# GpSimd's product of a scan with C in two instructions of 512 columns, the first behind the first scan only

**Profiler page.** One profiled execution on the slowest core, in us unless ns is written; L12 is line 12 of the kernel. 1 busy time (PEld: TensorE's weight loads), 2 busy tenths in 40 slices (PEclk: granted clock), 3 DMA queues, 4 the chain that ended last, 5 costly groups with the idle time before them and its releaser, 6 DMA issues.

```text
span 22332.4 us, 308099 instructions
## 1 busy us (share of the span) xinstructions
PE 15688.3 (70%) x79038; PEld 5844.5 (26%) x79038; DVE 15462.7 (69%) x13830; ACT 12745.8 (57%) x17547; POOL 14584.1 (65%) x7856
## 2 busy tenths in 40 slices
PE   7887878787878785666666666666666666666666
PEld 5261626353444431111111111111111111111111
DVE  3323232333223236999999999999999999999999
ACT  4655555555555564555555555555555555555555
POOL 0202021211112125999999999999999999999999
PEclk9998989898989896767777777777677776767767
DMA  0303021212112123455555545555555555555554
GB/s 24 69 17 74 21 68 27 61 35 53 43 43 51 37 59 131 165 165 163 167 163 162 166 162 166 164 163 166 162 165 165 163 167 163 164 165 164 166 164 155
DMA packets 838841, 2651.19 MB, mean 119 GB/s; under 512 B 172440, under 2 KB 208544, under 8 KB 828832
## 3 DMA queue, kind: packets, MB, share of 16 engines
q1 hardware_dynamic: 771488, 2599.19, 37.6%
q0 software_dynamic: 65536, 33.78, 0.8%
HBM read 2296.23 MB, written 50.59 MB: 105 GB/s over the span
## 4 chain that ended last, share of the span: by engine, by line
DVE 22%; issue 20%; POOL 12%; ACT 4%; DVEq 2%; PE 1%; POOLq 0%; DMA 0%; ACTq 0%; SPq 0%
DVE hs L1597 16%; POOL hc L1546 8%; DVE drive L1586 6%; POOL drive L1555 3%; ACT PSM L1343 1%; ACT L1343 1%; PE PSM L1194 1%; POOL dtx L1565 1%; DVEq L1596 1%; PE PSM L1177 0%; ACT L1451 0%; DVE ta L1620 0%; DVEq L1594 0%; ACT L1422 0%; ACT wm L1454 0%
## 5 line engine op out<-in xcount | busy, mean ns | idle before, releaser
L1597 DVE TENSOR_TENSOR_SCAN hs<-PSM,carry,drive 128x512 f32<-128x512 f32 x8208 | 9927.3, 1262 | 603.7 <-ACT PSM L1343 400.3
L1546 POOL TENSOR_TENSOR hc<-hs,cb 128x1024 f32<-128x1024 f32 x4104 | 9569.2, 2358 | 490.8 <-DVE hs L1597 438.4
L1177 PE MATMUL PSM<-hc,ident_m 64*64 64x512 f32 x32808 | 6414.9, 867 | 4626.8 <-POOL hc L1546 4612.2
L1343 ACT ACTIVATE PSM<-dt_,a_neg 128x512 f32<-128x512 f32 x8208 | 5565.3, 687 | 4062.6 <-DVE hs L1597 3952.9
L1177 PEld LDWEIGHTS PSM<-hc,ident_m 64*64 64x64 f32 x32808 | 1229.7, 171 | 9380.9 <-issue 9373.3
L1555 POOL TENSOR_TENSOR drive<-dtx,bb 128x1024 f32<-128x1024 f32 x1539 | 3629.7, 2358 | 0.0
L1586 DVE TENSOR_TENSOR drive<-PSM,bb 128x1024 f32<-128x1024 f32 x2565 | 3065.2, 1199 | 317.3 <-ACT PSM L1355 254.8
L526 POOL COPY scratch<-wcur 96x2560 f32<-96x2560 f32 (+1 forms) x96 | 289.2, 3031 | 3811.3 <-ACT wcur L453 2991.4
L516 ACT ACTIVATE Gs<-PSF,b1sp,sp_f 128x1024 f32<-128x1024 f32 x1536 | 1793.7, 1201 | 1300.2 <-PE PSF L390 1300.0
L405 PE MATMUL PSF<-Gs,wmix 128*32 128x512 f32 x6144 | 2075.4, 622 | 1.0
L727 DVE SCALAR_TENSOR_TENSOR scratch<-PSF,b_s,scratch 128x512 f32<-128x512 f32 x512 | 384.5, 751 | 2218.3 <-PE PSF L405 2218.3
(11 more groups left out here) (181 smaller groups left out, 13637.3 us busy)
## 6 DMA issues: line engine op xcount, KB each, us to landing
bb<-bc_dram SPq DMA_DIRECT2D x2052, 512.0 KB, 5.0
cb<-bc_dram SPq DMA_DIRECT2D x2052, 512.0 KB, 4.1
scratch<-wmix SPq DMA_DIRECT2D x2560, 80.0 KB
wmix<-in_wsp_dram SPq DMA_DIRECT2D x32, 1200.0 KB, 6.7
scratch<-h SPq DMA_DIRECT2D x480, 80.0 KB
shuf<-x_dram SPq DMA_DIRECT2D x528, 32.0 KB
u<-shuf SPq DMA_DIRECT2D x260, 64.0 KB, 2.7
bc_dram<-bcs SPq DMA_DIRECT2D x65, 256.0 KB, 4.2
```

The lines of the kernel that those rows point to most:

```text
L1177: m = nc.tensor.matmul(PS[cols, YB + a, :], ident_m[rows, rows], hc[rows, q % 4, dh, :], start=False, stop=False, skip_group_check=True, t ...
L1343: nc.scalar.activation(decay(q, dh), dt_[:, dh, :], ACT.Exp, scale=a_neg[:, q % PAIRS, 2 * (q // PAIRS) + dh:2 * (q // PAIRS) + dh + 1]).t ...
L1546: nc.gpsimd.tensor_tensor(hc[:, q % 4, :, :], hs[:, q % 4, :, :], row_of(cb, q), ALU.mult).then_inc(hc_done, 1)
L1597: v.tensor_tensor_scan(hs[:, q % 4, dh, :], decay(q, dh), drive[:, q % 4, dh, :], carry[:, q, dh:dh + 1], ALU.mult, ALU.add).then_inc(scan ...
```

**Timings so far.**

| what | value |
|---|---|
| profiled execution | 22333.93 us |
| its span | 22332.4 us |
| busy in 12000 to 15000 us: GpSimd | 2890.95 us |
| the same, VectorE | 2806.98 us |
| the same, TensorE | 1933.13 us |
| the same, ScalarE | 1755.41 us |
| VectorE scan `hs`, 128x512 | 8208 times, mean 1262 ns |
| GpSimd product `hc`, 128x1024 | 4104 times, mean 2358 ns |
| products from 8998.5 to 22321.4 us | 3997 |

**Computes.**

```python
def step(h, inputs):
    dt_t, x_t, B_t, C_t = inputs
    h = h * jnp.exp(dt_t[..., None] * A) + (dt_t * x_t)[..., None] * B_t[:, None, :]
    y = jnp.einsum('bds,bs->bd', h, C_t)
    return (h, y)
...
_, ys = lax.scan(step, h0, (...))
```

**Change tried.** The product of a unit is issued as two instructions, one per half of the channels. Each waits for its own scan; the waits for the row of C and for the slot of `hc` stand once, ahead of both. `hc_done` now counts two per unit, and its readers (TensorE's addition, VectorE's scan four units on, SyncE's load of C) wait for the second count of the unit they waited for before.

```diff
-        HC0 = 4
+        HC0 = 8
...
-                        sp.wait_ge(hc_done, HC0 + m * NU + used)
+                        sp.wait_ge(hc_done, HC0 + 2 * (m * NU + used))
...
-                pe.wait_ge(hc_done, n * NU + (q + 1 + HC0))
+                pe.wait_ge(hc_done, n * (2 * NU) + (2 * q + 2 + HC0))
...
             def product(n, q):
-                pool.wait_ge(scan_done, n * (2 * NU) + (2 * q + 2 + SCANS0))
                 pool.wait_ge(*row_in(c_in, n, q))
-
                 pool.wait_ge(red_done, n * NU + (q + 1 - 4 + RED0))
-                nc.gpsimd.tensor_tensor(hc[:, q % 4, :, :], hs[:, q % 4, :, :],
-                                        row_of(cb, q),
-                                        ALU.mult).then_inc(hc_done, 1)
+                for dh in range(2):
+                    pool.wait_ge(scan_done, n * (2 * NU) + (2 * q + dh + 1 + SCANS0))
+                    nc.gpsimd.tensor_tensor(hc[:, q % 4, dh, :], hs[:, q % 4, dh, :],
+                                            cb[:, q % (RING * GROUP), :],
+                                            ALU.mult).then_inc(hc_done, 1)
...
-                v.wait_ge(hc_done, n * NU + (q + 1 - 4 + HC0))
+                v.wait_ge(hc_done, n * (2 * NU) + (2 * (q - 3) + HC0))
```

**Predicted.** GpSimd was taken to set the second layer's pace. Per chunk, 6.4 us of added instruction cost less 2 us from earlier starts gave 4.4 us, about 280 us in all: 22331 + 280 = 22610, predicted 22600 us (22370 to 22830).

**Outcome.** Run time went up by 0.68%.

The kernel with the change takes 22489.77 us (median of 4 runs, 22475.6 to 22490.41) against 22332.38 us before (4 runs). The ratio is 1.0068, with a 95% interval of 1.0056 to 1.0081: about 157 us slower. The profiled execution took 22475.6 us, with a span of 22473.7 us.

A forecast was written before the change was run, and what follows sets the result against it.

The forecast's parts named there:

- Who sets the pace: Second layer: GpSimd busy 205.1 of 213.3 us per chunk, standing still some 8 us, nearly all behind scans (438.4 us in all).
- The cost of an instruction: GpSimd products: one added instruction per unit costs 0.14 us, 9 us per chunk, 575 us in all.
- What the waits give back: GpSimd's waits for scans: first halves start beside the second scan, ending a stretch of waits up to 1.15 us sooner.
- falls wholly on the path: Some 46 of 64 units per chunk, where GpSimd never waits: their 6.4 us of added cost all lengthens the run.
- (64 - 46) x 0.14 = 2.5 us per chunk: Added instruction cost in a chunk's remaining units: 2.5 us, expected to vanish partly in GpSimd's idle time.
- two stretches per chunk gain 1 us each: Stretches where GpSimd waits for scans: the earlier start gains about 1 us at each of two per chunk.
- strongest case against itself: GpSimd products: fixed cost only 0.04 us (164 us), earlier starts recover 219 us, about 22280 us; over 0.2% faster: chance 0.12.

**Why the prediction was right, and what was wrong in it.**

**The main cause of the outcome.** The change made the kernel 157 us slower (22489.77 against 22332.38 us, ratio 1.0068, 1.0056 to 1.0081) because GpSimd is the engine with the least slack in the second layer and each of the 4104 products got a second instruction, which costs 0.145 us: 2.45 us for the two halves where one product took 2.305. That is 595 us of work. The idle time ahead of its products, 490.8 us, fell to 62.3 us, which pays back 428.5 us; the 167 us that are left are the loss. With halves in 10 of 64 units only, those where GpSimd had to wait, the kernel was 143 us faster than before; with halves in the 54 others it was 326 us slower. So the loss comes from the instructions that were added where nothing waits.

**Who sets the pace: right, with a limit.** The forecast had GpSimd busy 205.1 of 213.3 us in a chunk, and the idle time nearly all behind scans. That held: 438.4 of 490.8 us stood behind scans, 51.5 behind TensorE. (The 331 waits of 1.27 us that the forecast set beside the 438.4 us belong to 421.7 us, those after 9000 us of the trace.) But VectorE was close behind: in 12000 to 15000 us of the kernel before it was busy 2806.98 us and GpSimd 2890.95, and the chain of work that ended last passed over VectorE for 22% of the span and over GpSimd for 12%. The two took turns, and with the change the path lay on GpSimd (31% against 4%).

**The cost of an instruction: right.** The forecast took 0.14 us from two lengths of a copy on GpSimd (2560 columns in 2320 ns, 5120 in 4451 ns) and the overlap of records. Measured are 0.145 us. The Trainium skill, GPSIMD Engine Reference, section 2.1 (Instruction dispatch), has each GpSimd instruction pay a software dispatch before its loop runs; the fixed part seen here agrees with that in kind. The Trainium skill, Perfetto Trace Analysis, section "GPSIMD Engine Instruction", advises to time such instructions by the spacing of starts and not by the reported duration; this trace bears it out, with 1282 ns reported for a half against 1225 ns from start to start.

**What the waits give back: mis-sized, this is the step that failed.** The forecast added 575 us of work and came to a net loss of 280 us, which let 575 - 280 = 295 us of the new work be paid back; measured are 428.5 us of idle time less. Two terms of that sum were too small.

- *That the extra time in the long stretches without a wait "falls wholly on the path".* It does not. With halves only in the 54 units where GpSimd hardly waited, 502 us of new work cost 326 us. In such a stretch the scans run ahead, and a slower GpSimd leaves the stretch with more old products still to do, so it waits less at the next stall of VectorE. With both halves behind the second scan, where nothing starts earlier, the kernel was 369 us slower and not 595, and the idle time was 271.2 us and not 490.8: 219.6 us were filled by the extra work alone. At one stall of 4.1 us GpSimd there had 1.78 us of old work left when the scans resumed, against 0.63 us in the kernel before, and then waited 0.76 us and not 1.98. The forecast had allowed (64 - 46) x 0.14 = 2.5 us per chunk for this, 161 us; its words let that vanish only in part, its sum leaves it out whole.
- *That two stretches per chunk gain 1 us each, 128 us.* There are three places with long waits in a chunk (118.5 us before unit 0, 138.7 before unit 8, 202.3 before units 55 and 56), and the earlier start was worth 369 - 157 = 212 us, 3.3 us per chunk, give or take some 45 us in all.

So the direction, the engine and the fixed cost were right, and the step that puts the extra time of the long stretches wholly on the path was wrong. The time came out 110 us below the forecast of 22600 us (22370 to 22830 us), because less of the loss stayed.

**The way to a faster kernel.** The forecast's strongest case against itself had the fixed cost at 0.04 us and 219 us given back by the earlier start, half of the idle time behind scans. The second figure came close (212 us), partly by luck, as nothing had been read for the half; the first did not (0.145 us). It is the count of instructions that turns the sign: with 642 more of them and not 4104, the kernel is faster.

**What to carry to other kernels.**

To start half of an instruction earlier costs one fixed instruction time at every place, and pays only where the engine really stands still: find the units in which it waits (here 3 spots in 64 units) and split only those. Extra work on an engine with slack is not lost in full even off its waits: here 595 us of new work cost 369 us without any earlier start. How far this depends on the four slots by which GpSimd can fall behind was not tried. Estimate the fixed cost from two lengths of an instruction of the same engine in the trace, and check the sum by work added less idle time removed; in the four changed kernels it came within some 25 us.

**What was not expected of the hardware.**

A copy and a product, which differ in their time per column (copy: (4451 - 2320) / 2560 = 0.83 ns; product: (2.305 - 1.225) us / 512 = 2.11 ns), have almost the same fixed part. From the records it is 189 ns for the copy and, with medians of 1267 ns for 512 columns (both halves behind the second scan) and 2353 ns for 1024 (before), 2 x 1267 - 2353 = 181 ns for the product; the change's own median of 1275 ns for 512 columns would give 197 ns. From start to start the product's is 145 ns. The Trainium skill, GPSIMD Engine Reference, section 3.1, gives 4497 ns for a tensor_tensor add of 2048 float32 columns on GpSimd. An estimate from this case's own numbers, 0.145 + 2048 x 0.00211 us = 4.47 us, is close to it, though no such instruction of that length ran here.
